# Neighbourhood attention on eight cores: scores three tiles ahead, and TensorE's work grouped by width

**Profiler page.** How to read it: one execution, slowest core, us unless ns; L and a number is a source line. 1 busy time by engine, 2 the same in 40 slices (tenths; PEclk the granted TensorE clock), 3 DMA queues, 4 the chain that set the end, 5 groups by cost and what they waited for, 6 DMA issues and landing times.

```text
span 1240.5 us, 36400 instructions; the slowest of 8 cores (1233.8 to 1240.5 us)
## 1 busy us (share of the span) xinstructions
PE 1106.2 (89%) x15964; PEld 963.5 (78%) x15964; DVE 776.9 (63%) x1233; ACT 457.3 (37%) x923; POOL 465.3 (38%) x485
## 2 busy tenths in 40 slices
PE   0995999999979998999999897999669999999997
PEld 0753888888868888888888885555569999999996
DVE  7884788888761111113333335555579999999996
ACT  1554788888773000001100001000145555555542
POOL 1355775233113300001000002445257777778751
PEclk9997999999889999999999998999879999999998
DMA  9499678887623000000000000000000000000000
GB/s 254 106 211 191 121 146 149 160 154 152 133 74 127 3 3 3 2 3 3 3 2 3 3 3 2 0 1 1 0 1 1 1 2 7 1 1 2 8 1 7
DMA packets 60709, 63.27 MB, mean 51 GB/s; under 512 B 15527, under 2 KB 56337, under 8 KB 60039
## 3 DMA queue, kind: packets, MB, share of 16 engines
q1 hardware_dynamic: 53015, 56.57, 21.5%
q10 hardware_dynamic: 7040, 3.02, 1.1%
q0 software_dynamic: 496, 1.35, 0.6%
HBM read 50.24 MB, written 10.69 MB: 49 GB/s over the span
## 4 chain that ended last, share of the span: by engine, by line
PE 78%; DVE 8%; DMA 4%; issue 4%; SPq 3%; DVEq 1%; ACT 1%; POOL 1%; POOLq 0%; ACTq 0%
PE ps L1334 26%; PE ps L1454 15%; PE ps L1371 8%; PE ps L1439 6%; PE ps L1270 5%; PE ps L1257 4%; DVE pad L1653 4%; PE ps L1185 4%; PE ps L1245 3%; PE ps L1300 2%; DMA XG<-in_x 1%; PE ps L1468 1%; PE ps L1295 1%; DMA qparts<-work 1%; SPq L522 1%
## 5 line engine op out<-in xcount | busy, mean ns | idle before, releaser
L1334 PE MATMUL ps<-pad,w1T 128*64 128x95 f32 (+4 forms) x6840 | 320.2, 248 | 34.2 <-DVE pad L1653 34.1
L1334 PEld LDWEIGHTS ps<-pad,w1T 128*64 128x64 f32 x6840 | 285.8, 138 | 69.0 <-DVE pad L1653 67.2
L1454 PE MATMUL ps<-Fwin,pad 128*128 128x176 f32 x1296 | 219.4, 315 | 6.5 <-issue 6.5
L1653 DVE SCALAR_TENSOR_TENSOR pad<-ps,pad 128x96 f32<-128x96 f32 x190 | 49.0, 258 | 278.1 <-PE ps L1334 278.1
L1454 PEld LDWEIGHTS ps<-Fwin,pad 128*128 128x128 f32 x1296 | 195.5, 191 | 8.4 <-issue 8.1
L813 POOL TENSOR_TENSOR pad<-pad 128x768 f32<-128x768 f32 x108 | 160.0, 1481 | 85.1 <-PE ps L1439 64.0
L1090 ACT ACTIVATE pad<-ps 128x384 f32<-128x384 f32 x216 | 94.4, 488 | 86.5 <-PE ps L1439 86.1
L729 POOL TENSOR_TENSOR work<-pad 128x392 f32<-128x392 f32 (+1 forms) x52 | 49.2, 977 | 192.1 <-DVE pad L1539 192.1
L845 ACT ACTIVATE tiny<-tiny 128x1 f32<-128x1 f32 x4 | 0.8, 202 | 299.2 <-DVE tiny L1530 299.2
L1604 DVE TENSOR_REDUCE pad<-ps 128x8 f32<-128x968 f32 x72 | 83.6, 1161 | 42.9 <-PE ps L1245 42.9
L1439 PE MATMUL ps<-cst,pad 128*128 128x128 f32 x693 | 98.6, 279 | 6.3 <-DVE pad L1837 4.4
(11 more groups left out here) (228 smaller groups left out, 1625.6 us busy)
## 6 DMA issues: line engine op xcount, KB each, us to landing
pad<-qparts SPq DMA_DIRECT2D x72, 192.0 KB, 5.2
pad<-values SPq DMA_DIRECT2D x132, 64.3 KB
XG<-in_x SPq DMA_DIRECT2D x4, 1152.0 KB, 12.5
qparts<-work SPq DMA_DIRECT2D x12, 384.0 KB, 7.2
XG<-in_x SPq DMA_DIRECT2D x12, 384.0 KB, 4.0
work<-in_L_conv_feat_s SPq DMA_DIRECT2D x1, 4096.0 KB
work<-kparts SPq DMA_DIRECT2D x36, 96.0 KB, 6.0
qparts<-work SPq DMA_DIRECT2D x12, 192.0 KB, 3.8
```

Source lines behind the costliest of these rows:

```text
L1334: m = mm(ps[o, bank, lo:hi], w1T[:, t, o], rows[:, src, t + lo:t + hi], start=False, stop=(t == 8))
L1454: i = mm(ps[:, 3 * (c % 2) + j // 2, 256 * (j % 2):256 * (j % 2) + WINS * CPG], PTS[(2 * c + j // 3) % 4][0:WK, 128 * (j % 3):128 * (j % 3 ...
L1653: V.scalar_tensor_tensor(out=rw, in0=ps[:, bank, 0:W].unsqueeze(1), scalar=0.0, in1=rw, op0=ALU.max, op1=ALU.add).then_inc(S["row_new"], 1)
```

**Timings so far.**

- time, median of 3: 1246.54 us (1239.05 to 1357.38)
- profiled execution, its own time: 1242.33 us
- its span (slowest core): 1240.5 us
- span of the other cores: 1233.8 to 1239.6 us
- PE busy: 1106.2 us (89%)
- DVE busy: 776.9 us (63%)
- ACT busy: 457.3 us (37%)
- POOL busy: 465.3 us (38%)

**Reference program.**

```python
# q, k, v: depthwise 3x3 of the normalised x, 8 heads of 16
# ri, ci: 8 rows / columns per query, stride 2, dilation 2, clamped at the border
k_win = k[:, R, Cc]; v_win = v[:, R, Cc]
logits = einsum('bijnd,bipjqnd->bijnpq', q * scale, k_win)
attn = softmax(logits.reshape(B, H, W, HEADS, KS * KS), axis=-1)
out = einsum('bijnpq,bipjqnd->bijnd', attn.reshape(...), v_win)
out = einsum('bchw,oc->bohw', out, proj_w[:, :, 0, 0]) + proj_b
```

**Patch.** TensorE makes scores three tiles ahead and ScalarE exponentials two. In a slot TensorE now does all full-width work first (transposes of n, projection of n - 3, turn of n - 2), then all half-width work (scores of n + 3, values of n - 1). The copy `PT`, the normalised output `On` and its turn `OT` get second buffers. VectorE's maximum and subtraction are split over two slots. SyncE's steps on the queries move one tile earlier against the loads of values, and GpSimd adds a tile's output one tile later.

```diff
-        PT = carve(HEADS * 128)
+        vBf = vB.rearrange("p i n -> p (i n)")
+        PT = [carve(HEADS * 128), vBf[:, 0:HEADS * 128]]
-        On = carve(128)
+        On = [carve(128), vBf[:, HEADS * 128:HEADS * 128 + 128]]
-        OT = carve(128)
+        OT = [carve(128), vBf[:, HEADS * 128 + 128:HEADS * 128 + 256]]
...
 # SyncE
-                tr, tc = divmod(n - VBUFS + 2, TC)
+                tr, tc = divmod(n - VBUFS + 3, TC)
...
 # GpSimd
-            for n in range(TILES0 + 2):
-                if there(n - 2):
-                    add_attention(n - 2)
+            for n in range(TILES0 + 3):
+                if there(n - 3):
+                    add_attention(n - 3)
...
 # ScalarE
             def slot(n):
+                for j in range(2):
+                    if there(n):
+                        act.wait_ge(S["pt_ps"], 2 * n + j + 1)
+                        if n >= 2:
+                            act.wait_ge(S["o_ready"], n - 1)
+                        nc.scalar.activation(PT[n % 2][0:KEYS, 512 * j:512 * j + 512], ps[0:KEYS, 4 + j, 0:512],
+                                             ACT.Copy).then_inc(S["pt_ev"], 1)
+                    if j == 0 and there(n - 3):
+                        projected(n - 3)
                 if there(n - 2):
-                    projected(n - 2)
...
+                    turned(n - 2)
+                if there(n + 2):
+                    exponentials(n + 2)
...
 # TensorE
             def weigh(n):
                 if n >= 2:
+                    pe.wait_ge(S["o_norm"], n - 1)
                     pe.wait_ge(S["pj_ev"], n - 1)
...
             def slot(n):
                 if there(n):
                     attend(n)
-                if there(n + 2):
-                    scores(n + 2)
-                if there(n - 1):
-                    pe.wait_ge(S["o_norm"], n)
-                    nc.tensor.transpose(ps[:, 6 + (n - 1) % 2, 0:128], On, ident).then_inc(S["ot_ps"], 1)
-                if there(n):
-                    weigh(n)
-                if there(n - 1):
-                    pe.wait_ge(S["ot_ev"], n)
-                    mm(ps[:, 6 + (n - 1) % 2, 128:256], sqT[:, 0, :], OT, start=True, stop=True
-                       ).then_inc(S["pj_ps"], 1)
+                if there(n - 3):
+                    pe.wait_ge(S["ot_ev"], n - 2)
+                    mm(ps[:, 6 + (n - 3) % 2, 128:256], sqT[:, 0, :], OT[(n - 3) % 2], start=True, stop=True
+                       ).then_inc(S["pj_ps"], 1)
+                if there(n - 2):
+                    pe.wait_ge(S["o_norm"], n - 1)
+                    if n >= 4:
+                        pe.wait_ge(S["ot_ev"], n - 3)
+                    nc.tensor.transpose(ps[:, 6 + (n - 2) % 2, 0:128], On[(n - 2) % 2], ident
+                                        ).then_inc(S["ot_ps"], 1)
+                if there(n + 3):
+                    scores(n + 3)
+                if there(n - 1):
+                    weigh(n - 1)
...
+            scores(2)
...
 # VectorE
             def slot(n):
-                if there(n + 1):
-                    masked_less_max(n + 1)
+                if there(n + 2):
+                    less_max(n + 2)
+                if there(n + 3):
+                    masked_max(n + 3)
                 if there(n - 1):
                     normalise(n - 1)
```

More of the change, by code:

```diff
@@ L974, in projected, with turned @@
                                      ).then_inc(S["pj_ev"], 1)
-            def slot(n):
-                if there(n - 2):
-                    projected(n - 2)
-                if there(n):
[L980 to L984, removed]
-                if there(n - 1):
[L987 to L990, removed]
-                if there(n + 1):
-                    exponentials(n + 1)
+            def turned(n):
+                act.wait_ge(S["ot_ps"], n + 1)
+                if n >= 2:
+                    act.wait_ge(S["pj_ps"], n - 1)
+                nc.scalar.activation(OT[n % 2].rearrange("p (a e b) -> p e a b", e=2, b=8),
+                                     ps[:, 6 + n % 2, 0:128].rearrange("p (e a b) -> p e a b", e=2, b=8),
+                                     ACT.Copy).then_inc(S["ot_ev"], 1)
+            def slot(n):
+                for j in range(2):
+                    if there(n):
+                        act.wait_ge(S["pt_ps"], 2 * n + j + 1)
+                        if n >= 2:
+                            act.wait_ge(S["o_ready"], n - 1)
[3 more added lines that the diff above has]
+                        projected(n - 3)
+                if there(n - 2):
+                    turned(n - 2)
+                if there(n + 2):
+                    exponentials(n + 2)
                 tr, tc = divmod(n, TC)
@@ L997, in _ @@
             exponentials(0)
-            for n in range(TILES0 + 2):
+            exponentials(1)
+            for n in range(TILES0 + 3):
                 slot(n)
@@ L1270, in weigh @@
                         i = mm(ps[64 * e:64 * e + 64, 6 + n % 2, 256 + VW * h:256 + VW * h + VW],
-                               PT[0:KEYS, 128 * h + 64 * e:128 * h + 64 * e + 64],
+                               PT[n % 2][0:KEYS, 128 * h + 64 * e:128 * h + 64 * e + 64],
                                VT[n % VBUFS][0:KEYS, 0 if n % TC == TC - 1 else e, h],
@@ L1307, in _ @@
             scores(1)
+            scores(2)
             pe.wait_ge(S["vt_ev"], 6)
-            for n in range(TILES0 + 1):
+            for n in range(TILES0 + 3):
                 slot(n)
@@ L1597, in _, with score_tile, masked_max, less_max @@
             v.wait_ge(S["qc_ps"], Q_CHUNKS)
-            def masked_less_max(n):
+            def score_tile(n):
                 par = n % 2
-                sc = ps[:, 2 * par:2 * par + 2, :].rearrange("p b (h k) -> p (b h) k", h=4)[:, :, 0:KEYS]
+                return ps[:, 2 * par:2 * par + 2, :].rearrange("p b (h k) -> p (b h) k", h=4)[:, :, 0:KEYS]
+            def masked_max(n):
                 v.wait_ge(S["s_ready"], n + 1)
-                V.tensor_reduce(smax[par], sc, AX.X, ALU.max)
+                V.tensor_reduce(smax[n % 2], score_tile(n), AX.X, ALU.max)
                 v.drain()
+            def less_max(n):
                 if n >= 2:
                     v.wait_ge(S["pt_ps"], 2 * (n - 1))
-                V.tensor_tensor(Sx[par], sc, smax[par].unsqueeze(2).broadcast_to([C, HEADS, KEYS]),
+                V.tensor_tensor(Sx[n % 2], score_tile(n), smax[n % 2].unsqueeze(2).broadcast_to([C, HEADS, KEYS]),
                                 ALU.subtract).then_inc(S["s_sub"], 1)
@@ L1617, in normalise @@
                 v.drain()
-                V.tensor_tensor(On.rearrange("p (h d) -> p h d", h=HEADS), O[:, :, 0:HD],
+                if n >= 2:
+                    v.wait_ge(S["ot_ps"], n - 1)
+                V.tensor_tensor(On[n % 2].rearrange("p (h d) -> p h d", h=HEADS), O[:, :, 0:HD],
                                 srec.unsqueeze(2).broadcast_to([C, HEADS, HD]), ALU.mult).then_inc(S["o_norm"], 1)
@@ L1634, in slot @@
                     tile_stats((n - 4) // STAT_TILES)
-            masked_less_max(0)
-            for n in range(TILES0 + 2):
+            for n in range(2):
+                masked_max(n)
+                less_max(n)
+            masked_max(2)
+            for n in range(TILES0 + 1):
                 slot(n)
```

**Effect.** New time over old: 1.0104, so slower.

| | before | after |
|---|---|---|
| time, median | 1241.40 us (9 runs) | 1255.92 us (9 runs) |
| ratio, 95% interval | | 1.0104 [1.0083, 1.0124] |
| span of the profiled execution (slowest core) | 1240.5 us | 1258.6 us |
| PE busy | 1106.2 us | 1104.1 us |
| attention, first scores to first recurrence product, median of 8 cores | 252.0 us | 262.9 us |

The change made the kernel 1.04% slower, about 12.9 us. Some executions of either kernel are longer because a few cores get a lower clock for part of the time; the ratios leave them out. TensorE's total work hardly moved. The attention is 10.9 us longer; it also began 1.6 us later in the profiled execution (median first scores at 116.9 instead of 115.3 us, with 6 us between the cores of either kernel), which is not explained.

A forecast was written before the change was run, and what follows sets the result against it. TensorE was taken to bound the attention at 3.25 us a tile, with the queries' queue taking back most of 9 to 19 us; about 5 us plus a little more made 6 to 9 us off 1246.5, so 1239 us, range 1226 to 1255.

The forecast's parts named there:

- the forecast gain of 6 to 9 us: Whole kernel: about 5 us from rows without reloads plus a little from rows whose reload is in time, off 1246.5 us.
- A tile gets 0.13 to 0.27 us shorter, because TensorE changes width twice instead of four times.: Attention loop on TensorE: two width changes fewer per tile save 0.13 to 0.27 us, 9 to 19 us over 72 tiles.
- VectorE and ScalarE each need near 3.0 us a tile, but don't hold TensorE.: Attention loop: each engine's own work is near 3.0 us, so a tile can't fall much under 3.05 us.
- The queue of the queries needs 20.7 us a row, more than the 19.5 us of the tiles.: Queries' store and reload: 20.7 us per six tiles against 6 x 3.25 = 19.5 us, taking most of the saving back.
- TensorE already waits 8.1 us for the reloads.: Attention before the change: TensorE was read as waiting 8.1 us in seven places for the queries' reloads.
- In the eight rows with reloads there is no gain or a small loss.: Attention rows with reloads, eight or so: queries needed a tile sooner, values' buffers free a tile later; no gain or small loss.
- The round trip: Queries' way through memory and back: about 6 us out, 2 us issue, 5 us back.
- The prediction's own way to the other side: Rows with reloads: the round trip closes a loop with the values' later release, 1.5 us more on ten rows, 1261 us.
- The four other rows give 5 us.: Attention rows without reloads: 24 tiles at 0.2 us each, about 5 us saved.

**Why the prediction was wrong.**

The time was forecast at 1239 us, slightly faster, and came out 1.04% slower, 1255.9 us. The main cause is the lead of the queries, which are stored to memory row by row and loaded back in another layout (the reload). The scores moved from two to three tiles ahead, so they need a row's queries a tile sooner, while the store and the reload start no sooner. In two rows followed from the store to the scores, a round trip of 12.5 to 13.2 us met only 11.2 to 11.5 us of room; over all cores and rows the room fell from a median of 14.7 to 11.5 us. With the reloads left out, the ten middle rows of the changed kernel took 186.2 us instead of 204.8: 18.6 us lost to them, against 1.6 us in the kernel before (195.0 against 196.6).

The sum was also taken off 1246.5 us, the median of three runs; nine runs give 1241.4, off which the forecast gain of 6 to 9 us would have given 1232 to 1235 us.

Step by step:

- *A tile gets 0.13 to 0.27 us shorter, because TensorE changes width twice instead of four times.* The size was right: 3.06 us instead of 3.25, and 8.8 us less over the ten middle rows when no reload disturbs them (186.2 against 195.0). That the widths alone make it is not shown: leads and buffers changed with them. With the scores put back between transposes and projection the tile was 3.84 us, of which 0.55 us was a new wait for ScalarE; 3.29 us are left, which fits. The Trainium skill has the mechanism, in "TensorEngine Tiling (Array Packing)", Key Properties: changing the tiling mode drains the engine. The trace agrees as far as the lone full-width transpose between half-width groups took 0.26 us and behind another full-width group 0.20 us.
- *VectorE and ScalarE each need near 3.0 us a tile, but don't hold TensorE.* Right in what it was needed for. They were a little less busy, 2.9 and 2.8 us a tile (core 6 before the change, 17.16 and 16.80 us in the 19.48 us of six tiles), and TensorE stayed without gaps at 3.06 us a tile.
- *The queue of the queries needs 20.7 us a row, more than the 19.5 us of the tiles.* Wrong. One interval between two stores, on the slowest core, was taken for the queue's pace. On core 6, where every middle row took 19.5 or 19.6 us and TensorE never waited for queries, the same interval went from 17.8 to 20.6 us. On five of the eight cores nearly all middle rows ran at 19.5 us, and with the reloads left out the kernel before stayed where it was (1.0011 [0.9956, 1.0067]). The queue was in time, with little to spare; it was not the pace.
- *TensorE already waits 8.1 us for the reloads.* Wrong by a factor of two: the view of one line adds the products' waits (3.7 us) and their weight loads' (4.4 us), which are nearly the same time. On six of the eight cores there were 0 to 1.3 us.
- *In the eight rows with reloads there is no gain or a small loss.* This is the step that failed. The mechanism was named, a tile of lead less, but it was priced as if it could only eat the gain. The round trip stood in the prediction at about 13 us, which is right (12.5 to 13.2 in the two rows followed), but it was never set against the room, 13.7 us in a row before the change and a tile less after it. TensorE's waits rose to 12.5 us a core and the middle ten rows lost 8.2 us net; they are ten rows with reloads, not eight. The values' buffers also come free two tiles later against the scores, not one; SyncE's steps, moved one tile earlier, give one of them back. The prediction's own way to the other side, 1.5 us more on each of ten rows and 1261 us, came nearer: the reloads took 1.9 us a row, of which the shorter tiles gave back 0.9. Two runs pin it down. The kernel before with only the queries' steps one tile later was 1.0070 [1.0014, 1.0126], with the middle rows 12.9 us longer and no faster tile in it. The changed kernel with the queries' whole way one tile sooner came back to 1.001 [0.9952, 1.0067], with 4.4 us of waits for queries a core.
- *Nothing was said of the clock.* A wait of 3.04 us was followed by 11 us at a granted clock of 0.53 to 0.54, two tiles of 5.2 us instead of 3.06, so it cost over 4 us more than itself. A wait of 1.27 us on another core was followed by 14 us at 0.50, and one of 2.19 us by none. Of the 18.6 us that the reloads cost, 12.5 are waits and about 6 go with such slower tiles: 3.5 us on the cores that had the lower level for 10 us in these rows, 11.1 us on the one that had it for 27.
- *The four other rows give 5 us.* There are only two others. They gave 2.9 us in the first and 0.8 us in the last, and the pipeline's ends took more back: 2.9 us more before the first transposes and 3.5 us more behind the last ones, where the deeper order needs further slots that wait for one another. Of the start, 1.8 us came back when the warming products were moved into the wait for VectorE. The end was seen in the traces only, and nothing was tried on it.

Put together: -8.8 us for the shorter tiles in the middle rows, +17.0 us for the reloads (18.6 - 1.6), +2.7 us for the ends with their rows, which is the 10.9 us measured for the stage. The sum has to close, since its terms are cuts of the same traces. The 2 us or so that the whole kernel lost beyond it are not explained.

**What to carry to other kernels.**

A deeper software pipeline moves the deadlines of its inputs as well. Before making a consumer run a tile further ahead, measure the time from the producer's store to the consumer's first use, subtract the round trip, and shift the producer by as many slots as the consumer, plus what the faster pace takes. Read such slack on several cores: here the slowest core of the profile was the one where it had already run out, and it looked like a limit of the queue. And price a wait on TensorE with the clock behind it, not only with its own length, which did not tell here whether the clock would fall.

**What the runs showed of the hardware.**

A wait of 3.04 us was followed by about half of TensorE's granted clock for 11 us, one of 1.27 us by half for 14 us, and waits of 2.02 and 2.19 us by the full clock: below 3 us the length of a single wait did not tell. With the groups of a tile sorted into full and half width, together with longer leads and second buffers, a tile took 3.06 instead of 3.25 us. The way of a row's queries through memory took 12.5 to 13.2 us from store to use in the two rows followed (11.7 to 14.9 in the 60 rows that waited), 5.6 to 6.1 us of it from the issue of the store to the issue of the reload that waits for it. The Trainium skill, in "DMA: Bandwidth & Descriptors", Rules for kernel authors, says to issue a DMA early and to wait on its semaphore late; the run with the queries' way one tile sooner agrees, TensorE's waits for queries falling from 12.5 to 4.4 us a core.
